# A ring of three PSUM banks for maxima and side work in the first attention, with VectorE's side work moved forward, and the residual's copies moved into two norms

**Trace summary.** One profiled execution on the slowest core, in us unless ns is written; L12 is line 12 of the kernel. 1 busy time (PEld: TensorE's weight loads), 2 busy tenths in 40 slices (PEclk: granted clock), 3 DMA queues, 4 the chain that ended last, 5 costly groups with the idle time before them and its releaser, 6 DMA issues. The chain is left out here.

```text
span 4189.4 us, 131358 instructions
## 1 busy us (share of the span) xinstructions
PE 3399.6 (81%) x54119; PEld 2118.1 (51%) x54119; DVE 3088.5 (74%) x7658; ACT 1871.6 (45%) x4392; POOL 1096.2 (26%) x1947
## 2 busy tenths in 40 slices
PE   5999999998769740897468999999778999998519
PEld 1222222222347540565337778877457788876414
DVE  7776777773866561455677999999778999997477
ACT  1555566666234300333336665555346655554200
POOL 1000110000000066454016543332145643332000
PEclk6999999999879855898559999999679999999559
DMA  6033222110000111223200000000000000000118
GB/s 139 1 53 52 52 53 50 39 21 10 0 1 1 61 47 46 60 68 96 86 6 10 9 9 9 9 9 6 4 8 10 14 9 9 9 4 8 46 62 301
DMA packets 102447, 155.93 MB, mean 37 GB/s; under 512 B 17060, under 2 KB 63017, under 8 KB 101824
## 3 DMA queue, kind: packets, MB, share of 16 engines
q1 hardware_dynamic: 87616, 120.28, 11.3%
q0 software_dynamic: 13088, 23.06, 1.9%
q10 hardware_dynamic: 1152, 4.19, 0.2%
HBM read 103.21 MB, written 45.30 MB: 35 GB/s over the span
## 5 line engine op out<-in xcount | busy, mean ns | idle before, releaser
L2057 ACT ACTIVATE s_E<-s_Y,s_M 128x9 f32<-128x9 f32 (+38 forms) x2048 | 656.7, 393 | 624.7 <-DVE s_M L1970 622.9
L343 DVE TENSOR_REDUCE half_max<-bm 128x1 f32<-128x512 f32 x1024 | 653.0, 685 | 226.5 <-PE bm L264 222.4
L1871 PE MATMUL g_x<-s_ik,s_iqm 128*32 128x1 f32 (+63 forms) x16384 | 673.2, 280 | 25.5 <-DVE g_o L1953 11.6
L455 ACT ACTIVATE E<-sc 128x1024 f32<-128x1024 f32 x512 | 521.3, 1025 | 356.6 <-PE sc L278 344.9
L1965 DVE SCALAR_TENSOR_TENSOR s_Y<-s_Y,g_x 128x9 f32<-128x9 f32 (+38 forms) x2048 | 576.2, 281 | 47.3 <-PE g_x L1871 1.2
L1883 PE MATMUL g_p<-mats,s_E 128*128 128x128 f32 x3072 | 449.2, 283 | 42.4 <-ACT s_E L2057 38.8
L264 PE MATMUL bm<-ks,qs 96*128 96x512 bf16 x1024 | 415.2, 408 | 75.4 <-DVE half_max L343 44.3
L1871 PEld LDWEIGHTS g_x<-s_ik,s_iqm 128*32 128x32 f32 x16384 | 392.1, 116 | 151.9 <-issue 74.7
L1883 PEld LDWEIGHTS g_p<-mats,s_E 128*128 128x128 f32 x3072 | 339.8, 144 | 108.9 <-ACT s_E L2057 64.9
L264 PEld LDWEIGHTS bm<-ks,qs 96*128 96x128 bf16 x1024 | 99.1, 97 | 549.8 <-DVE half_max L343 459.3
L1970 DVE TENSOR_REDUCE s_M<-s_Y 128x4 f32<-128x8 f32 (+56 forms) x512 | 350.7, 685 | 0.3
(11 more groups left out here) (353 smaller groups left out, 5238.2 us busy)
## 6 DMA issues: line engine op xcount, KB each, us to landing
e_spread<-d_gate SPq DMA_DIRECT2D x64, 512.0 KB
d_parts<-parts SPq DMA_DIRECT2D x8, 1536.0 KB, 5.9
qs<-d_parts SPq DMA_DIRECT2D x96, 128.0 KB, 8.2
ks<-d_parts SPq DMA_DIRECT2D x96, 128.0 KB, 12.2
me_xg<-d_xs SPq DMA_DIRECT2D x144, 65.0 KB, 1.9
mc_yb<-d_ys SPq DMA_DIRECT2D x8, 1024.0 KB, 5.7
resid<-in_x SPq DMA_DIRECT2D x8, 512.0 KB, 7.9
rden<-d_den POOLq DMA_DIRECT2D x16, 256.0 KB, 4.0
```

What stands on the lines that cost most here:

```text
L343: dve.tensor_reduce(half_max[n // SETS % 2][:, idx // 2, idx % 2:idx % 2 + 1], bm[n % 2][:, :], AX_X, ALU.max).then_inc(max_done, 1)
L455: act.activation(E[:, G % 2, h, :], sc[n % 2][:, :], ACT.Exp, scale=0.25).then_inc(exp_done, 1)
L1871: mm = pe.matmul(x_ps[u % 3][32 * b:32 * (b + 1), rho % 2, 0:n + 1], iqm[n // WINDOW % 2][:, b, x0:x0 + D, :], s.ik[:, b, rho, 0:n + 1], s ...
L2057: act.activation(E[:, m % 2, rho, 0:m + 1], Y[:, D * (m % YR) + rho, 1:2 + m], ACT.Exp, bias=M[:, D - 1 + D * m + rho:D + D * m + rho]).th ...
```

**Starting point.**

| | us |
|---|---|
| median of three runs | 4186.32 (4183.96 to 4190.07) |
| the profiled execution | 4191.07 |
| its span in the trace | 4189.4 |
| TensorE busy | 3399.6 (81%) |
| VectorE busy | 3088.5 (74%) |
| ScalarE busy | 1871.6 (45%) |
| GpSimd busy | 1096.2 (26%) |

**Task.**

```python
x = L0_conv(x)                        # group norm, 8-head attention over 1024 positions, projection, + x
x = x + L1_conv(gn(x))                # depthwise and pointwise convolution
t = to_tokens(x)                      # 8 images of 1024 tokens, 128 channels
t = t + L2_attn(ln(t))                # causal attention
t = t + L2_ffn(ln(t))                 # 16 experts, two for each token
t = t + L3_attn(ln(t))                # run-length scores by a scan along diagonals, 8 heads
t = t + L3_ffn(ln(t))                 # 8 experts, Sinkhorn gates
# L0_conv, the part around the change
w = softmax(einsum('bct,bcs->bts', q * s, k * s).astype(f32)); a = einsum('bts,bcs->bct', w, v)
out = xf + einsum('oc,bcl->bol', proj_w, a) + proj_b[:, None]
```

**Change tried.**

1. The bank `misc` and the two banks `bm` become a ring of three, `shared`. All products that used either take its banks in the order in which TensorE issues them (`turns`), and each waits until the product three turns earlier has been read for the last time (`freed`).
2. DVE does its part of an event behind the third maximum of the group and in front of the fourth, no longer behind the eighth. For T (`late`) it is behind the seventh, and TensorE does a T in the second half of the group. ACT does its part behind the second exponential (T: behind the fourth). The reciprocals stay behind the eighth maximum.
3. `spill_residual` and its two blocks go. The eight DMAs that write the residual out are issued by SP inside the block of norm n4, behind the loads of the third attention's constants, which also move there from a block of their own, with POOL's preparation of them. The eight DMAs that read it back are issued inside the block of norm n5, each with its semaphore, and TensorE's turn of image b waits for that of b.

The diff, cut to its core:

```diff
-        misc = psum("misc", HALF)
-        bm = [psum(f"bm{i}", HALF) for i in range(2)]
+        shared = [psum(f"shared{i}", HALF) for i in range(3)]
...
+        turns = [("misc", k) for k in range(len(first_events) - 1)]
+        turns += [("bm", n) for n in range(SETS)]
+        turns += [("misc", len(first_events) - 1)]
+        turns += [("bm", n) for n in range(SETS, BM * LEAD)]
+        late = {G for G in event if order[event[G]][0] == "T"}
+        for G in range(GROUPS + 6):
+            units = [("bm", n) for n in bm_units(G)]
+            cut = 7 if G in late else 3
+            turns += units[:cut] + ([("misc", event[G])] if G in event else []) + units[cut:]
+        place = {turn: i for i, turn in enumerate(turns)}
+
+        def bank(kind, k):
+            return shared[place[kind, k] % 3]
+
+        def freed(engine, kind, k):
+            i = place[kind, k] - 3
+            if i < 0:
+                return
+            kind, k = turns[i]
+            if kind == "bm":
+                engine.wait_ge(max_done, k + 1)
+            else:
+                last, m = order[k]
+                done = {"v": v_done, "a": rest_done, "T": negmax_done, "num": attn_done, "proj": result}[last]
+                engine.wait_ge(done, m + 1)
...
-                if n >= 2:
-                    pe.wait_ge(max_done, n - 1)
-                pe.matmul(bm[n % 2][:, :], qs[u % RING][0:KROWS, h, tile * P:(tile + 1) * P],
+                freed(pe, "bm", n)
+                pe.matmul(bank("bm", n)[:, :], qs[u % RING][0:KROWS, h, tile * P:(tile + 1) * P],
...
-                        if half == 0 and G in event:
+                        if G in event and half == (G in late):
                             pe_misc(pe, event[G])
...
                 for G in range(GROUPS + 6):
-                    for n in bm_units(G):
+                    cut = 7 if G in late else 3
+                    for n in bm_units(G)[:cut]:
+                        dve_reduce(dve, n)
+                    if G in event:
+                        dve_misc(dve, event[G])
+                    for n in bm_units(G)[cut:]:
                         dve_reduce(dve, n)
...
-                    if G in event:
-                        dve_misc(dve, *order[event[G]])
...
-                        if h == 2 and G in event:
-                            act_misc(act, *order[event[G]])
+                        if G in event and h == (3 if G in late else 1):
+                            act_misc(act, event[G])
...
-def token_norm(nc, t, tag, eps):
+def token_norm(nc, t, tag, eps, on_sync=None, on_pool=None, arrived=None):
...
                 def turn_in(b):
+                    if arrived:
+                        pe.wait_ge(arrived[b], 16)
...
 def layer3_attention(nc, t, io, d_resid):
-    spill_residual(nc, t, d_resid, 0)
...
+            def load(sp):
                 for dst, src in loads:
                     sp.dma_start(dst, src).then_inc(loaded, 16)
+                for b in range(B):
+                    sp.dma_start(d_resid[:, b * T:(b + 1) * T], t.resid[:, b * T:(b + 1) * T]).then_inc(spilled, 16)
                 sp.wait_ge(loaded, 16 * len(loads))
+                sp.wait_ge(spilled, 16 * B)
...
+            token_norm(nc, t, "n4", "eps5", on_sync=load, on_pool=prepare)
...
-    spill_residual(nc, t, d_resid, 1)
+
+
+def last_norm(nc, t, d_resid):
...
+        def fetch(sp):
+            for b in range(B):
+                sp.dma_start(t.resid[:, b * T:(b + 1) * T], d_resid[:, b * T:(b + 1) * T]).then_inc(arrived[b], 16)
+
+        token_norm(nc, t, "n5", "eps5", on_sync=fetch, arrived=arrived)
```

More of the change, by code:

```diff
@@ L222, in bm_units @@
             return range(BM * (G + LEAD), BM * (G + LEAD + 1)) if G + LEAD < GROUPS else range(0)
+        turns = [("misc", k) for k in range(len(first_events) - 1)]
[21 more added lines that the diff above has]
+                engine.wait_ge(done, m + 1)
         with nc.Block() as block:
             def pe_misc(pe, k):
-                if k:
-                    last, m = order[k - 1]
-                    done = {"v": v_done, "a": rest_done, "T": negmax_done, "num": attn_done, "proj": result}[last]
-                    pe.wait_ge(done, m + 1)
                 kind, n = order[k]
+                misc = bank("misc", k)
+                freed(pe, "misc", k)
                 if kind == "a":
@@ L342, in dve_reduce @@
                 dve.wait_ge(mm_b, n + 1)
-                dve.tensor_reduce(half_max[n // SETS % 2][:, idx // 2, idx % 2:idx % 2 + 1], bm[n % 2][:, :], AX_X, ALU.max
+                dve.tensor_reduce(half_max[n // SETS % 2][:, idx // 2, idx % 2:idx % 2 + 1], bank("bm", n)[:, :], AX_X, ALU.max
                                   ).then_inc(max_done, 1)
@@ L351, in dve_rowmax, with dve_low @@
                                   ).then_inc(rowmax_done, 1)
-            def dve_low(dve, u):
+            def dve_low(dve, u, misc):
                 dve.wait_ge(negmax_hi, u + 1)
@@ L362, in dve_recip, with dve_misc @@
                 dve.reciprocal(rcol[:, :], den[:, :]).then_inc(recip_done, 1)
-            def dve_misc(dve, kind, n):
+            def dve_misc(dve, k):
+                kind, n = order[k]
+                misc = bank("misc", k)
                 if kind == "a":
@@ L367, in dve_misc @@
                 elif kind == "T":
-                    dve_low(dve, n)
+                    dve_low(dve, n, misc)
                 elif kind == "num":
@@ L389, in _ @@
                     dve.memset(ks[i][KROWS:KROWS + MROWS, :, :], 1.0).then_inc(ones_set, 1)
-                for i in range(4):
-                    dve_rest(dve, 4 + i, misc[:, :])
+                for k in range(2, 6):
+                    dve_misc(dve, k)
                 dve.wait_ge(cleared, 3)
@@ L395, in _ @@
                 dve_rowmax(dve, 0)
-                dve_low(dve, 0)
+                dve_misc(dve, 6)
                 for n in range(SETS, BM * LEAD):
@@ L425, in act_hi, with act_v @@
                                bias=t.vec(("q_b", "k_b")[w])).then_inc(hi_done, 1)
-            def act_v(act, n):
+            def act_v(act, n, misc):
                 b, j = n // 2, n % 2
@@ L435, in act_v, with act_neg @@
                                misc[:, :].rearrange("p (t h d) -> p t h d", t=4, h=HEADS), ACT.Copy).then_inc(v_done, 1)
-            def act_neg(act, u):
+            def act_neg(act, u, misc):
                 act.wait_ge(maxT, u + 1)
@@ L455, in act_exp, with act_misc @@
                 act.activation(E[:, G % 2, h, :], sc[n % 2][:, :], ACT.Exp, scale=0.25).then_inc(exp_done, 1)
-            def act_misc(act, kind, n):
+            def act_misc(act, k):
+                kind, n = order[k]
+                misc = bank("misc", k)
                 if kind == "a":
@@ L460, in act_misc @@
                 elif kind == "v":
-                    act_v(act, n)
+                    act_v(act, n, misc)
                     if n % 2 == 1 and n // 2 + 1 < B:
@@ L464, in act_misc @@
                 elif kind == "T":
-                    act_neg(act, n)
+                    act_neg(act, n, misc)
             @block.scalar
@@ L471, in _ @@
                     act_hi(act, i, sc[i // 2][:, i % 2 * HALF:(i % 2 + 1) * HALF])
-                for kind, n in first_events:
-                    act_misc(act, kind, n)
+                for k in range(len(first_events)):
+                    act_misc(act, k)
                 for G in range(GROUPS + 2):
@@ L761, in token_norm @@
         with nc.Block() as block:
+            if on_sync:
+                block.sync(on_sync)
+            if on_pool:
+                block.gpsimd(on_pool)
             @block.tensor
@@ L1617, in moe @@
         moe_combine(nc, t, m)
-def spill_residual(nc, t, d_resid, back):
-    with nc.semaphore(f"spilled{back}") as spilled, nc.Block() as block:
-        @block.sync
-        def _(sp):
-            for b in range(B):
-                dram, sbuf = d_resid[:, b * T:(b + 1) * T], t.resid[:, b * T:(b + 1) * T]
-                sp.dma_start(*((sbuf, dram) if back else (dram, sbuf))).then_inc(spilled, 16)
-            sp.wait_ge(spilled, 16 * B)
 D = 4
@@ L2184, in layer3_attention @@
 def layer3_attention(nc, t, io, d_resid):
-    spill_residual(nc, t, d_resid, 0)
     with ExitStack() as ctx:
         s = Scan(nc, ctx)
-        with nc.sbuf_tensor("s_sel_in", [H3, 2 * NB, P], F32) as sel_in, nc.semaphore("s_loaded") as loaded, \
-                nc.semaphore("s_woke") as woke, nc.Block() as block:
+        sem = Semaphores(nc, "s_")
+        ctx.callback(sem.give_back)
+        loaded, spilled = sem("loaded"), sem("spilled")
+        with nc.sbuf_tensor("s_sel_in", [H3, 2 * NB, P], F32) as sel_in:
             loads = [(s.w3[:, :], io["w3"]), (s.head_mask[:, :], io["head_mask"]), (s.lanes[:, :, :], io["lanes"]),
@@ L2211, in layer3_attention @@
                 scan_rows(nc, t, s, grp, d_resid)
-    spill_residual(nc, t, d_resid, 1)
+def last_norm(nc, t, d_resid):
+    with ExitStack() as ctx:
```

(7 more changed lines are left out.)

9 lines of the change are left out of this document (2 added, 7 removed).

**Forecast.** It took TensorE and DVE to be bound by the banks between them. Gains of 91.0, 9.4, 22.7 and 8.9 sum to 132.0: 4059.1 from the profiled execution, 4054.3 against the median; it said 4056 us, range 4038 to 4084.

**After the run.** The kernel now needs 3.2% less time.

| | before | change |
|---|---|---|
| median, us | 4185.14 (4182.84 to 4190.07, 4 runs) | 4052.86 (4049.84 to 4054.36, 4 runs) |
| the profiled execution | 4191.07 | 4049.84 |
| its span | 4189.4 | 4048.0 |

The ratio is 0.9681, 95% interval 0.9665 to 0.9698: faster by 132.3 us, against 132.0 forecast as a sum, and 4056 forecast as a time. Between the two profiled executions the difference is 141.2.

The account below looks back on a forecast made before the run.

Parts of the forecast that it names:

- part 1: First attention's 118 groups: with three banks no bm waits, so a quiet group takes 5.70 us, together 672.6.
- What was weighed there: Rival for the loop: the ring brings nothing, only the 41 us outside the loop stay, 4145; chance 0.02.
- part 2: Loop groups with events: TensorE's added steps sum to 70.2 us, plus 5.6 for queued maxima in 80 events.
- The move: Side work ahead of the fourth maximum: makes the ring possible, else TensorE and DVE lock; priced together with the ring.
- parts 3 and 4: In the loop: longer DVE waits at g = 2's reciprocal cost TensorE 18.6 us; lower clock next to waits costs 12.
- the rival that ends slower: Clock stays at the lower level in the loop: quiet groups 11.4 us; with half the groups so, 4392; chance 0.02.
- The new wait of g = 4: Multiplication at g = 4 waiting for reciprocals spread back: between 0 and 3.2 us in each of seven images, taken as 0.
- part 5: Ahead of group 0: bm starts on the tile's landing and maxima come every 0.635 us; gain 9.4.
- part 6: Residual copies hidden in norms: gain 22.7 us at n4 and 8.9 at n5, its first image landing 3.6 behind issue.
- n5 under 4 behind its first read-back: Sign at norm n5: TensorE starts under 4 us behind the read-back's first issue, where it was 12.92.
- DVE waiting 5: Sign in image 1: DVE waits 5 us at the reciprocal, still some 29 behind the stacking's first issue.
- TensorE's wait for maxima from 412 to under 60: Sign in the first attention: TensorE's total wait for maxima falls from 412 us to under 60.

Follow-up runs that it names:

- experiment 4: The change, norms included, with a ring of two banks in place of three: 4142.48 us, ratio 0.9898 against the kernel before.
- Experiment 3: The kernel before with only DVE's, ACT's and T's places moved as in the change, banks as before: 4142.37 us, ratio 0.9893.
- experiment 5: The change with DVE's side work and its turn in the ring behind the fourth maximum, one later: 4101.61 us, ratio 0.9781 against the kernel before.
- second profile: The change run again unaltered, on a second chip: 4057.66 us, ratio 0.9674 against the kernel before.
- experiment 6: The change with g = 2's reciprocal behind g = 3, its num at g = 5, proj at g = 13, except last image: 4029.31 us, ratio 0.9609.
- Experiment 1: The kernel before, attention unchanged, with only the residual's copies and constants' loads moved into norms n4 and n5: 4154.78 us, ratio 0.9935.
- experiments 2: The kernel before with only the ring of three and the moved side work, norms and spill blocks as before: 4080.57 us, ratio 0.9748.

**Why the prediction was right, point by point.**

The loop's length comes out within 1.3 us, but of terms that were each off and balance, so that closeness is luck; the mechanism of each part is not. The measured split is made from the lengths of groups in the change's trace.

| term | forecast | measured |
|---|---|---|
| 118 quiet groups | 672.6 (5.70) | 669.1 (5.67) |
| what events add | 75.8 | 85.1 |
| denominators and clock | 30.6 | 23.6 (22.8 of it in g = 3) |
| the 118 groups | 779.0 | 777.8 |
| gain in the loop | 91.0 | 92.2 |
| gain ahead of group 0 | 9.4 | 12.1 |
| gain at n4 | 22.7 | 22.9 |
| gain at n5 | 8.9 | 7.6 |
| sum | 132.0 | 134.8 |

**The bank** (part 1): right, and shown by experiment 4, which differs from the change by one bank, and by 3, where the places of the side work are those of the change and the pair of bm still waits. What was weighed there from the Trainium skill, "TensorE: Matmul & The Clock Gate", section "HAM oscillation", is one kernel in which double-buffering in PSUM brought no further gain. It doesn't carry over to this kernel: the third bank brings 92 us.

**Events** (part 2): the cover that I stepped is there. The a of g = 9 of image 5, from its first scores at 692.44:

```profile
693.75 0.38 PE L286 MATMUL shared<-ks,qs 96*128 96x512 bf16 x1
694.04 1.12 PE L257 MATMUL shared<-xnb,mats 128*128 128x512 f32 x2
695.10 1.06 PE L314 MATMUL acc<-E,vx 128*32 128x512 f32 x8
...
696.76 0.59 PE L286 MATMUL shared<-ks,qs 96*128 96x512 bf16 x2
```
```profile
695.93 0.75 DVE L358 SCALAR_TENSOR_TENSOR rest<-shared,vecs,parts 128x512 f32<-128x512 f32 x1 [0.74 <-ACT parts L451]
```

DVE's part ends at 4.24, the sixth bm starts at 4.54 (the second of the pair, 0.22 behind 696.76): 0.30 to spare, as forecast. What was mis-sized is the event's own step. It is 1.06 from its start to acc, not 0.95, and 0.29 behind its bm, not 0.22. The second is a short wait for the maximum three turns back (L257 in the waits above, 9.9 us in 24), which I had not stepped. The 0.11 of the first came with it, but no run shows why: the weights of the a, loaded 0.16 ahead of its matmul in the kernel before (660.53 and 660.69), are here loaded only as the wait ends, at 694.04. An a adds 1.05 where I had 0.93 with the 0.07 for queued maxima; 52 such events make 6. Num adds 1.90 where I had 1.79, T 0.25 where I had 0.17.

**The move**: its use in this change was argued as a lock that the old place would bring. The order of turns says so (the sixth bm waits for the event's last reader, which would stand behind the eighth maximum), but no kernel was run that way. Experiment 3 shows that it also has a worth by itself, some 38 to 45 us (27 of it in events, up to 20 in the waits for denominators), which I had folded into the ring's, and experiment 5 that its place, with its turn, is sharp. A split of the loop's gain into move and ring depends on the order in which they are made; only the sum was forecast.

**Denominators and clock** (parts 3 and 4): the reciprocal of image 1, in the timeline of the change (answers to the earlier trace rows):

```profile
198.14 2.65 SPq L564 DMA_DIRECT2D qs<-d_parts  x6
...
225.84 0.35 DVE L384 RECIPROCAL rcol<-den 128x32 f32<-128x32 f32 x1 [3.27 <-DMA den<-d_den]
```

It stands 27.7 behind the stacking, not 29.1; in the six images of this profile it is 27.0 to 29.1, in the second one of the same kernel 27.0 to 30.5. "That interval is a transfer's and stays" was right in kind, but the interval differs by up to 3 us between images and executions, and so do the waits: 18.3 us in six images here (48.3 - 30.0) and 20.8 in six there, against 21 forecast. I had the clock at the lower level for 36 us. Short windows around its falls add up to 22 (5 of them in group 0: the granted clock is 0.50 from 103.59 to 108.80), and 28 in the same way before. The fall came where I looked for it, behind a wait, for example in image 1:

```profile
226.79 0.39 PE L286 MATMUL shared<-ks,qs 96*128 96x512 bf16 x1 [2.44 <-DVE half_max L365]
227.02 0.60 PE L300 MATMUL sc<-qs,ks 98*128 98x512 bf16 x2
...
228.21 1.02 PE L300 MATMUL sc<-qs,ks 98*128 98x512 bf16 x2
...
231.76 0.60 PE L300 MATMUL sc<-qs,ks 98*128 98x512 bf16 x2
```

Two scores take 0.60, then 1.02, then 0.60 again. Outside such places, and behind the first 5 us of group 0, the clock stays at its upper level, so the rival that ends slower has no support here. The new wait of g = 4, taken as 0, never came. What came is a wait that the prediction didn't weigh: at the num of g = 1, which moved forward as well, once in the change (1.8 us, image 4), once in its second profile (3.6, image 4, where the group takes 9.32 instead of 7.57) and once in experiment 6 (4.0).

**Ahead of group 0** (part 5): bm starts at 54.85 and the first maximum at 55.57, as forecast (54.8 and 55.5). The step that was off is DVE's pace. I took 2.54 / 4 = 0.635, but 2.54 runs to the end of the last one and so holds one duration, 0.69, and three steps: (2.54 - 0.69) / 3 = 0.62 in the loop. Ahead of it the 64 maxima take 38.4 (55.57 to 93.96), 0.60 each. That accounts for the 12.1 in place of 9.4.

**The residual** (part 6): at n4 the forecast holds to 0.2. At n5 the first image lands 4.9 behind its issue; the 3.6 was the least of eight landings, and nothing said that it was the first one's. With the barrier's 0.4 that makes 12.92 - 4.92 - 0.4 = 7.6.

**What would show it**: three of the signs were wrong. "n5 under 4 behind its first read-back" is 4.92, "DVE waiting 5" in image 1 is 3.27, and "TensorE's wait for maxima from 412 to under 60" is 166.6. I had subtracted only the loop's waits that cost time. Most of the rest are waits of weight loads (PEld) behind acc, as at 721.91 in the quiet group above: the bank's maximum was the second of the four from 719.50, over by 720.9, and PE was in acc until then. They cost nothing and were in the 412 as well.

**The median.** The terms make 134.8, and the profiled executions differ by 141.2. Of the other 6.4, 1.0 is the stretch from the last group with maxima to the last exponential (42.7 to 41.7), and 4.8 lies between that and n4, almost all of it code that is the same: 982.4 before, 977.6 in the change, and 973.9, 976.8 and 983.0 in experiments 1 to 3. Experiment 1 has the very code of the kernel before there and is 8.4 shorter, so this is variation between executions. So the 132.3 between the medians and the 132.0 forecast agree better than the terms do.

**What to carry to other kernels.**

Two engines that wait for each other, with neither full by its own steps (2.85 and 2.54 of 3.15 us here), can be bound by what lies between them: step both through one period by start times, find the one wait that ends last, and ask what one more buffer does to it. Two kinds of work in separate banks can share a ring, if each reader takes its turn early enough; try its place one step to either side, for one maximum later cost 44 us here (one earlier was not tried). When an engine gets faster, look at the slow round trips it used to cover: moving the reader of a late DMA one group later gave 28 us more (23 of them seen in the loop), for a few lines of a table, whereas moving the DMAs only gave the lateness to the next small transfer.

**What the runs showed that was not expected.**

- Small transfers behind stacks of 128 KB DMAs: the reading of the denominators is issued 11.2 behind their writing (208.19 to 219.41 in the change, image 1), where it took 6.1 with no stacking in the way (209.75 to 215.86 in the kernel before, with only the writing of the parts beside it), and 2.2 behind the loop, with neither (948.0 to 950.2 there).
- The loop's waits for the denominators depend on the execution. In experiment 1, with the attention of the kernel before unchanged, the 118 groups take 857.5, where the kernel before took 870.0, and g = 3 makes all of that: 56.5 instead of 68.7 in seven images. In experiment 3 it waited in only two images. In image 4 the num of g = 1 waited in the change, its second profile and experiments 2 and 6, and no experiment asks why. What sets all this stays open; a profile of one execution can be off by 12 us in this term alone.
- The pace of maxima is 0.60 start to start where their rows say 0.685 each: consecutive ones overlap, and busy time counts that once.
